# Value blocks of the last three key tiles moved from ahead of the loop into the first head pair's periods

## The chip, the cores and the metric

One Trainium2 chip runs the program on eight NeuronCores, each with its engines TensorE (PE), VectorE (DVE), ScalarE (ACT), GpSimd (POOL) and SyncE (SP), which issues the DMAs. The metric is the device time in microseconds of the slowest core. The engines run in order, each its own instruction stream, and meet only at semaphores.

## The reference

Two transformer-like layers on `x` of shape (2, 1024, 128). The change touches only the first attention, which is, for each batch row (1024 tokens, 16 heads of width 64):

```python
qkv = data @ W_qkv + b_qkv                     # data is the normalised x, (1024, 128)
q, k, v = qkv[:, :1024], qkv[:, 1024:2048], qkv[:, 2048:]    # each split into 16 heads of 64
scores = einsum('nqhd,nkhd->nhqk', q, k)
attention = softmax(scores / sqrt(64), axis=3)
out = einsum('nhql,nlhd->nqhd', attention, v) @ W_out + b_out
```

After it come a mixture of eight experts, a linear attention and a second mixture of experts, each with a layer norm and a residual.

## The kernel before

**Tiling.** Each core takes one batch row whole through the first attention (four cores do the same row, each with its own quarter first) and its quarter of it after the linear attention. The 16 heads are 8 pairs (`PAIRS`). A pair has two halves of 512 queries; a half has 8 key tiles of 128 keys (`KEY_TILES`). A unit `u` is one key tile of one half: `score(u)` writes the products of both heads into one of two PSUM buffers, ScalarE's `exponential(u)` (L668) turns them into probabilities in a ring of eight SBUF buffers, `weigh(u)` (L437) multiplies them with the values, and GpSimd (L1081) adds them up into `key_sum`.

**The loop.** A period `n` holds two units, so a half is four periods, a pair eight, and the whole attention 64. TensorE's order in a period is written out (L574 to L587): one pair of max products (`first`), `score(2n)`, `score(2n+1)`, a second pair of max products (`second`), the `early` items, then `weigh(2n-2)` and `weigh(2n-1)` (none in period 0), then the `late` items. `places(n)` (L119) says which items lie where. The max products (L370) go to the PSUM buffer `mx`; VectorE reduces each to maxima (L815), and the next pair of products waits for that reduction.

**Side work.** All early and late items share one PSUM bank, `misc`. `take(name)` makes TensorE wait until the item before it has been released through the semaphore `misc_free`. The items are: `kd` and `q` (keys and queries of the next pair, L346 to L348; ScalarE copies the leading part, VectorE makes the rest, L823 for `q`, L832 to L848 for `kd`, and VectorE releases the bank), `row` (the maxima as a row, L389), `v` (values of the second half of the heads, one key tile each), `sum` (L447), `proj` (the output projection, L474), `bias_row` (the value bias times W_out, eight float32 products recorded as sixteen, L516) and `bias_wide` (that row spread over the partitions, L522, which waits for `bias_made`).

**VectorE's order.** It is also written out (L978 to L995): in period `n` first the reduction of the period's first max products, then the rest of a `kd` or `q` that was late in period `n-1` (`behind_first`), then the second reduction, then this period's `early` items and its other `late` ones. An early `kd` is thus treated at the end of its own period.

**The head.** Ahead of the loop TensorE makes the first maxima (`find_first_max`, L370), the first queries and keys, and the values of the first half of the heads, `first_v(kt)` for all eight key tiles, in the two banks of `scores[1]`. ScalarE copies the first five (L657), VectorE the last three (L793). VectorE's `negate(0)` (L809) needs all eight first maxima. Then `shift_row(0)` (L389) and period 0 follow. `score(1)`, which overwrites `scores[1]`, waits for all eight copies. ScalarE's and VectorE's halves of `split_weights(1)` (L616, L760) make `w_hi` and `w_lo` for the next pair; `kd` of pair 1 in period 0 needs them.

Of the kernel before, what the change touches and what calls it, by code (L numbers as in the profile page):

```python
# [40 lines left out]
KEY_TILES = TOKENS // P  # L41
# [52 lines left out]
def wait(eng, sem, value):  # L94

    if value > 0:
        eng.wait_ge(sem, value)
# [22 lines left out]
def places(n):  # L120

    st, p = divmod(n, PERIODS)
    half = n // UNIT_PERIODS
    nxt = st < PAIRS - 1  # L130
    first, second, early, late = [], [], [], []
    if half + 1 < HALVES:
        i = 2 * (n % UNIT_PERIODS)
        first, second = [("max", half + 1, i)], [("max", half + 1, i + 1)]
    if p == 0:
        early = [("kd", st + 1, 0)] if nxt else []
        late = [] if st else [("bias_row", 0)]
    elif p == 1:
        early = [("sum", 2 * st - 1)] if st else []
        late = [("kd", st + 1, 1)] if nxt else []  # L140
    elif p == 2:
        late = [("q", st + 1, 0)] if nxt else []
    elif p == 3:
        early = [("proj", 2 * st - 2)] if st else []
        late = [("row", 2 * st + 1)]
    elif p == 4:
        early = [("v", 2 * st)] if st < PAIRS // 2 else []
    elif p == 5:
        early = [("sum", 2 * st)] if nxt else []
        late = [("q", st + 1, 1)] if nxt else [("token_sum", 2 * st)]  # L150
    elif p == 6:
        if not nxt:
            second = [("token_proj", 2 * st)]
        late = [("proj", 2 * st - 1)] if st else [("bias_wide", 0)]
    elif p == 7:
        early = [("v", 2 * st + 1)] if st < PAIRS // 2 else []
        late = [("row", 2 * st + 2)] if nxt else []
    return first, second, early, late
# [11 lines left out]
def attention(nc, m, s):  # L170
# [11 lines left out]
    with ExitStack() as ctx:  # L182
# [6 lines left out]
        bv_cols, bias_row = sb("bv_cols", [P, PAIRS]), sb("bias_row", [1, P])  # L189
# [9 lines left out]
        v = sb("v", [P, KEY_TILES, HEADS * HD])  # L199
# [35 lines left out]
        LAST = PAIRS - 1  # L235
        FIRST_MAXIMA = 2 * TILES
        NORMAL = HALVES - 2
        SCALAR_V = 5

        every = [places(n) for n in range(PAIRS * PERIODS)]  # L240
        in_mx, in_misc = {}, {}
# [73 lines left out]
        def tensor(pe):  # L315
# [40 lines left out]
            def first_v(kt):  # L356
                if kt == 0:
                    pe.wait_ge(s["wv_split"], 1)
                    pe.wait_ge(s["chain_lo"], 2)
                wait(pe, s["v_copied"], min(kt - 1, SCALAR_V))  # L360
                wait(pe, s["v_fetched"], kt - 1 - SCALAR_V)
                project_v(scores[1][:, kt % 2, :], kt, 0).then_inc(s["v_made"], 1)

            def max_pair(out, half, qt, kc):
# [28 lines left out]
            def score(u):  # L393

                half, kt = divmod(u, KEY_TILES)
                st, c = divmod(half, 2)
                out, b, tok = scores[u % 2], st % 2, slice(kt * P, (kt + 1) * P)
                wait(pe, s["exp_done"], u - 1)
                if u == 0:
                    pe.wait_ge(s["first_lo"], 3)  # L400
                    pe.wait_ge(s["first_free"], FIRST_MAXIMA)
                elif u == 1:
                    pe.wait_ge(s["v_copied"], SCALAR_V)
                    pe.wait_ge(s["v_fetched"], KEY_TILES - SCALAR_V)
                elif u == 4:
                    pe.wait_ge(s["first_lo"], 4)
                if st > 0:
                    if kt == 0:
                        taken(("q", st, c))
                    if kt % 4 == 0 and c == 0:  # L410
                        taken(("kd", st, kt // 4))
                restart = kt < 2
                lead, rest = keys[b][:, lead_tile(kt)], kd_lo[b][:, tok]
                for part, (k_part, queries) in enumerate(((lead, q_hi), (lead, q_lo), (rest, q_hi))):
                    for h in range(2):
                        last = nc.tensor.matmul(out[:, h, :], k_part[HALF[h], :], queries[b][HALF[h], C[c]],  # L416
                                                start=restart and part == 0, stop=not restart and part == 2,
                                                skip_group_check=True)
                if restart:
                    taken(("row", half))  # L420
                    for h in range(2):
                        last = nc.tensor.matmul(out[:, h, :], ones_row[HALF[h], :], shift[HALF[h], :],  # L422
                                                start=False, stop=True, skip_group_check=True)
                last.then_inc(s["scores_ready"], 1)

            def weigh(u):

                half, kt = divmod(u, KEY_TILES)
                st = half // 2
                pe.wait_ge(s["exp_done"], u + 1)  # L430
                if kt == 0:
                    wait(pe, s["raw_ready"], half)
                    if half == HALVES // 2:
                        taken(("v", KEY_TILES - 1))
                for h in range(2):
                    cols = slice(st * P + h * HD, st * P + (h + 1) * HD)
                    last = nc.tensor.matmul(pv[HALF[h], :], v[:, kt, cols], probs[:, u % RING, h, :],  # L437
                                            start=kt == 0, stop=kt == KEY_TILES - 1)
                last.then_inc(s["weighed"], 1)
# [61 lines left out]
            def beside(name):  # L501
# [17 lines left out]
                elif what == "bias_wide":  # L519
                    pe.wait_ge(s["bias_made"], 1)  # L520
                    out = take(name)
                    nc.tensor.matmul(out[:, 0:P], m.ones[0:1, :], bias_row[:, :], start=True, stop=True  # L522
                                     ).then_inc(s["misc_full"], 1)
                elif what == "v":
                    if name[1] == 0:
                        pe.wait_ge(s["wv_split"], 2)
# [39 lines left out]
            beside(("kd", 0, 1))  # L566
            first_v(4)
            find_first_max(7)
            for kt in range(SCALAR_V, KEY_TILES):
                first_v(kt)  # L570
            pe.wait_ge(s["filled"], 1)
            shift_row(0)

# [20 lines left out]
        def scalar(act):  # L594
# [81 lines left out]
            def fetch(name):  # L676
# [3 lines left out]
                    lead_q(name)  # L680
                elif what == "kd":
                    lead_k(name)
                elif what == "v":
                    nc.scalar.copy(v[:, name[1], C[1]], got(name)[:, :]).then_inc(s["misc_free"], 1)
                elif what == "row":
# [66 lines left out]
        def vector(dve):  # L752
# [33 lines left out]
            def chain_rest(k, d):  # L786
                dve.wait_ge(s["chain_hi"], k + 1)
                nc.vector.tensor_tensor(xT_lo[:, chain_cols(d)], turned_chain(d), xT_hi[:, chain_cols(d)].bitcast(F32),
                                        ALU.subtract).then_inc(s["chain_lo"], 1)

            def fetch_v(kt):
                dve.wait_ge(s["v_made"], kt + 1)
                nc.vector.tensor_copy(v[:, kt, C[0]], scores[1][:, kt % 2, :]).then_inc(s["v_fetched"], 1)  # L793

            def first_maximum(i):
                kc, qt = divmod(i, TILES)
# [174 lines left out]
            for i in range(3, FIRST_MAXIMA):  # L971
                first_maximum(i)
            negate(0)
            for kt in range(SCALAR_V, KEY_TILES):
                fetch_v(kt)
            split_weights(1)
            behind_first = []
            for n, (first, second, early, late) in enumerate(every):  # L978
# [1094 lines left out]
         "w_qkv1", "b_qkv1", "w_o1", "b_o1", "Wr", "W1", "b1", "W2", "b2"]  # L2073

SEMAPHORES = """
bias_made chain_hi chain_lo chain_normal chain_turned v_fetched cleared data_dve data_hi data_lo data_normal data_root
data_turned data_var eps_ready exp_done ffn_loaded filled first_free first_full first_ka first_lo ident0 ident_ready
inv_stored inv_sum_ready inverted k_lead ka_ready key_block_added keys_added last_inverted last_keys last_scaled misc_free misc_full
mx_free mx_full neg_max_ready normalised pair_loaded q_lead raw_ready scores_ready sum_cols_ready v_copied v_made
# [86 lines left out]
```

## Time and profile before

| what | value |
|---|---|
| median of 3 runs | 481.13 us (479.94 to 481.54) |
| the profiled execution, its own time | 482.55 us |
| its span, slowest core (core 2) | 480.7 us |
| spans of the other seven cores | 475.6 to 477.2 us |
| TensorE busy on core 2 | 451.4 us, 94% |
| GpSimd / VectorE / ScalarE busy | 66% / 60% / 51% |

The profile is of one execution. The span runs from the first to the last instruction of a core; the execution's own time is 1.85 us longer than the slowest span. The table above is from its page. The timelines give the start of each instruction on an engine, and in brackets how long the engine had been idle and who released it. Starts are therefore the surer numbers: the ends of matmuls are modelled, and a product's duration overlaps with the next one's start. All starts named below are of core 2 unless another core is named.

### The profile page before, as it was taken

How to read it: one execution, taken by the hardware profiler on the slowest of the kernel's cores; microseconds unless marked ns; L12 is line 12 of the kernel's file. 1: busy time of each engine (PE TensorE's matmuls, PEld its weight loads, DVE VectorE, ACT ScalarE, POOL GpSimd, SP SyncE). 2: the span in 40 equal slices, each digit the busy share in tenths (PEclk: the TensorE clock that was granted, in tenths of full speed). 3: DMA queues.
4: the chain of work that ended last, by engine and by line, in shares of the span. 5: the costliest groups of instructions: out<-in, count | busy, mean ns of one | idle time of the engine just before them, and what ended most of it. 6: DMA issues, size and time to landing. Idle time of an engine off the chain costs nothing.

```text
span 480.7 us, 7715 instructions; the slowest of 8 cores (475.6 to 480.7 us)
## 1 busy us (share of the span) xinstructions
PE 451.4 (94%) x2895; PEld 241.2 (50%) x2895; DVE 289.7 (60%) x566; ACT 245.6 (51%) x370; POOL 318.5 (66%) x188
## 2 busy tenths in 40 slices
PE   3979999999999999999999999999997999979995
PEld 1445444545455454544545454544464453525895
DVE  5674567646655664666576476655459446693433
ACT  3753556455544644564464554554544665412654
POOL 4345978889797897979889898889964936000000
PEclk9998999999999999999999999999999989989999
DMA  3200000211010110104111000100001900000000
GB/s 108 45 12 1 2 9 26 29 34 35 0 45 2 34 19 15 33 3 84 1 35 28 8 24 2 35 24 2 23 1 64 284 5 1 1 0 1 1 1 11
DMA packets 30936, 13.08 MB, mean 27 GB/s; under 512 B 17450, under 2 KB 27828, under 8 KB 30900
## 3 DMA queue, kind: packets, MB, share of 16 engines
q1 hardware_dynamic: 30900, 12.60, 11.4%
q8 instruction: 23, 0.38, 0.3%
q14 instruction: 13, 0.11, 0.1%
HBM read 12.34 MB, written 0.19 MB: 26 GB/s over the span
## 4 chain that ended last, share of the span: by engine, by line
PE 83%; DVE 11%; ACT 3%; POOL 1%; issue 1%; DMA 1%; SPq 0%; POOLq 0%; DVEq 0%
PE pv L437 25%; PE scores L416 15%; PE mx L370 10%; DVE maxima L815 3%; PE misc L474 3%; PE misc L346 3%; PE C_half L116 2%; PE misc L447 2%; PE misc L348 2%; PE scores L422 2%; PE misc L347 2%; PE A_half L1647 2%; PE B_half L1647 1%; PE B_half L1519 1%; DVE stats_half L1091 1%
## 5 line engine op out<-in xcount | busy, mean ns | idle before, releaser
L1081 POOL TENSOR_TENSOR key_sum<-key_sum,probs 128x1024 f32<-128x1024 f32 (+1 forms) x96 | 222.0, 2313 | 44.5 <-ACT probs L668 37.1
L815 DVE TENSOR_REDUCE maxima<-mx 128x2 f32<-128x1024 f32 x120 | 146.8, 1223 | 102.8 <-PE mx L370 102.7
L668 ACT ACTIVATE probs<-scores 128x1024 f32<-128x1024 f32 x128 | 124.3, 1023 | 65.6 <-PE scores L416 53.4
L437 PE MATMUL pv<-probs,v 128*64 128x512 f32 x512 | 123.6, 603 | 0.0
L437 PEld LDWEIGHTS pv<-probs,v 128*64 128x64 f32 x512 | 32.0, 136 | 55.0 <-issue 44.8
L370 PE MATMUL mx<-keys,q_hi 64*128 64x512 f32 x224 | 57.2, 507 | 0.7
L416 PE MATMUL scores<-q_hi,keys 64*128 64x512 f32 x256 | 54.0, 418 | 0.0
L416 PE MATMUL scores<-q_hi,kd_lo 64*128 64x512 f32 x256 | 50.6, 390 | 0.0
L416 PE MATMUL scores<-q_lo,keys 64*128 64x512 f32 x256 | 50.3, 389 | 0.0
L1081 POOL TENSOR_TENSOR key_sum<-probs 128x1024 f32<-128x1024 f32 (+1 forms) x16 | 37.3, 2332 | 7.9 <-ACT probs L668 7.9
L370 PEld LDWEIGHTS mx<-keys,q_hi 64*128 64x128 f32 x224 | 21.1, 184 | 38.6 <-DVE maxima L815 20.3
L416 PEld LDWEIGHTS scores<-q_hi,kd_lo 64*128 64x128 f32 x256 | 24.1, 184 | 5.6
L416 PEld LDWEIGHTS scores<-q_lo,keys 64*128 64x128 f32 x256 | 24.2, 185 | 5.2
L628 ACT ACTIVATE q_hi<-misc,b_qk 128x512 fp32r<-128x512 f32 x16 | 11.0, 689 | 30.5 <-PE misc L348 30.5
L416 PEld LDWEIGHTS scores<-q_hi,keys 64*128 64x128 f32 x256 | 24.4, 187 | 3.2 <-ACT probs L668 0.8
L686 ACT CAST shift<-misc 128x512 bf16<-128x512 f32 x16 | 9.4, 586 | 30.4 <-PE misc L389 30.4
L116 PE MATMUL C_half<-ident_bf 128*128 128x512 bf16 x71 | 18.7, 408 | 3.5 <-DVE own_shift L1122 3.0
L1065 POOL TENSOR_TENSOR heads_out<-raw,inv_sum 128x512 f32<-128x512 f32 x14 | 19.1, 1362 | 2.6 <-DMA inv_sum<-inv_sums 2.5
L674 ACT COPY raw<-pv 128x512 f32<-128x512 f32 x16 | 9.4, 588 | 19.5 <-PE pv L437 19.5
L474 PEld LDWEIGHTS misc<-w_out,heads_out 128*64 128x64 f32 x224 | 12.7, 137 | 7.5 <-issue 7.5
L474 PE MATMUL misc<-w_out,heads_out 128*64 128x128 f32 x224 | 15.0, 275 | 1.5 <-DVE q_lo L823 1.5
L346 PE MATMUL misc<-xT_hi,w_hi 128*128 128x512 f32 x32 | 16.3, 508 | 0.0
(342 smaller groups left out, 637.1 us busy)
## 6 DMA issues: line engine op xcount, KB each, us to landing
inv_sum<-inv_sums SPq DMA_DIRECT2D x28, 128.0 KB, 2.9
w_raw<-in_L_ffn_W_dram SPq DMA_DIRECT2D x8, 256.0 KB, 5.7
w<-in_L_ffn_W_dram SPq DMA_DIRECT2D x8, 256.0 KB, 7.1
w_raw<-in_L_attn_W_qkv_dram SPq DMA_DIRECT2D x8, 128.0 KB, 2.2
sum_cols<-row_sum SPq DMA_DIRECT2D x56, 1.0 KB, 1.7
x<-in_L_attn_data_dram SPq DMA_DIRECT2D x4, 128.0 KB, 4.0
probs<-in_L_attn_W_qkv_dram SPq DMA_DIRECT2D x2, 256.0 KB, 5.1
w_out<-in_L_attn_W_out_dram SPq DMA_DIRECT2D x1, 512.0 KB
```

The source lines that it names most:

```text
L116: nc.tensor.matmul(bank[:, 0:BANK], m.ident_bf[:, :], m.ident_bf[:, :].unsqueeze(1).broadcast_to([P, TILES, P]), start=True, stop=True)
L346: nc.tensor.matmul(out[:, :], w_hi[:, j, :], xT_hi[:, cols], start=True, stop=False)
L370: last = nc.tensor.matmul(out[:, h, :], q_hi[st % 2][HALF[h], tok], of, start=True, stop=True)
L416: last = nc.tensor.matmul(out[:, h, :], k_part[HALF[h], :], queries[b][HALF[h], C[c]], start=restart and part == 0, stop=not restart and p ...
L437: last = nc.tensor.matmul(pv[HALF[h], :], v[:, kt, cols], probs[:, u % RING, h, :], start=kt == 0, stop=kt == KEY_TILES - 1)
L474: last = nc.tensor.matmul(out[HALF[j], t * P:(t + 1) * P], heads_out[:, tok], w_out[:, half // 2, :], start=True, stop=True)
L628: nc.scalar.activation(q_hi[st % 2][:, C[c]], ps[:, :], ACT.Identity, bias=b_qk[:, st, 0:1]).then_inc(s["q_lead"], 1)
L668: nc.scalar.activation(probs[:, u % RING, :, :], scores[u % 2][:, :, :], ACT.Exp, scale=HD ** -0.5).then_inc(s["exp_done"], 1)
L815: nc.vector.tensor_reduce(maxima[:, i // 2, :, i % 2], mx[:, :, :], X, ALU.max).then_inc(s["mx_free"], 1)
L1065: nc.gpsimd.tensor_tensor(heads_out[:, :], raw[:, :], inv_sum[:, :], ALU.mult).then_inc(s["normalised"], 1)
L1081: nc.gpsimd.tensor_tensor(key_sum[half % 2][:, heads, :], old, probs[:, u % RING, heads, :], ALU.add).then_inc(s["keys_added"], 1)
L1647: last = nc.tensor.matmul(EOUT1[e % 2][:, t * P:(t + 1) * P], hidden1[c][:, t * P:(t + 1) * P], w2[:, e, c, :], start=c == 0 and t == 0, s ...
```

## The change

- The loop ahead of the first period that made the value blocks of key tiles 5, 6 and 7 goes away on TensorE, and with it VectorE's three copies (`fetch_v`) and their semaphore.
- The three blocks become items `("first_v", 5)`, `("first_v", 6)` and `("first_v", 7)`, early in periods 1, 2 and 3 of the first pair. They go to `misc`, and ScalarE copies them out (at the place of early items, after the period's exponentials).
- `weigh(u)` of key tiles 5, 6 and 7 in the first half waits for the item's release.
- `bias_row` moves from late in period 0 to early in period 6 (the seventh period), where `bias_wide` stays late.

```diff
--- before.py
+++ after.py
@@ -134,14 +134,14 @@
         first, second = [("max", half + 1, i)], [("max", half + 1, i + 1)]
     if p == 0:
         early = [("kd", st + 1, 0)] if nxt else []
-        late = [] if st else [("bias_row", 0)]
     elif p == 1:
-        early = [("sum", 2 * st - 1)] if st else []
+        early = [("sum", 2 * st - 1)] if st else [("first_v", 5)]
         late = [("kd", st + 1, 1)] if nxt else []
     elif p == 2:
+        early = [] if st else [("first_v", 6)]
         late = [("q", st + 1, 0)] if nxt else []
     elif p == 3:
-        early = [("proj", 2 * st - 2)] if st else []
+        early = [("proj", 2 * st - 2)] if st else [("first_v", 7)]
         late = [("row", 2 * st + 1)]
     elif p == 4:
         early = [("v", 2 * st)] if st < PAIRS // 2 else []
@@ -151,6 +151,7 @@
     elif p == 6:
         if not nxt:
             second = [("token_proj", 2 * st)]
+        early = [] if st else [("bias_row", 0)]
         late = [("proj", 2 * st - 1)] if st else [("bias_wide", 0)]
     elif p == 7:
         early = [("v", 2 * st + 1)] if st < PAIRS // 2 else []
@@ -235,7 +236,7 @@
         LAST = PAIRS - 1
         FIRST_MAXIMA = 2 * TILES
         NORMAL = HALVES - 2
-        SCALAR_V = 5
+        FIRST_V = 5
 
         every = [places(n) for n in range(PAIRS * PERIODS)]
         in_mx, in_misc = {}, {}
@@ -357,8 +358,7 @@
                 if kt == 0:
                     pe.wait_ge(s["wv_split"], 1)
                     pe.wait_ge(s["chain_lo"], 2)
-                wait(pe, s["v_copied"], min(kt - 1, SCALAR_V))
-                wait(pe, s["v_fetched"], kt - 1 - SCALAR_V)
+                wait(pe, s["v_copied"], kt - 1)
                 project_v(scores[1][:, kt % 2, :], kt, 0).then_inc(s["v_made"], 1)
 
             def max_pair(out, half, qt, kc):
@@ -400,8 +400,7 @@
                     pe.wait_ge(s["first_lo"], 3)
                     pe.wait_ge(s["first_free"], FIRST_MAXIMA)
                 elif u == 1:
-                    pe.wait_ge(s["v_copied"], SCALAR_V)
-                    pe.wait_ge(s["v_fetched"], KEY_TILES - SCALAR_V)
+                    pe.wait_ge(s["v_copied"], FIRST_V)
                 elif u == 4:
                     pe.wait_ge(s["first_lo"], 4)
                 if st > 0:
@@ -428,6 +427,8 @@
                 half, kt = divmod(u, KEY_TILES)
                 st = half // 2
                 pe.wait_ge(s["exp_done"], u + 1)
+                if half == 0 and kt >= FIRST_V:
+                    taken(("first_v", kt))
                 if kt == 0:
                     wait(pe, s["raw_ready"], half)
                     if half == HALVES // 2:
@@ -521,6 +522,8 @@
                     out = take(name)
                     nc.tensor.matmul(out[:, 0:P], m.ones[0:1, :], bias_row[:, :], start=True, stop=True
                                      ).then_inc(s["misc_full"], 1)
+                elif what == "first_v":
+                    project_v(take(name), name[1], 0).then_inc(s["misc_full"], 1)
                 elif what == "v":
                     if name[1] == 0:
                         pe.wait_ge(s["wv_split"], 2)
@@ -566,8 +569,6 @@
             beside(("kd", 0, 1))
             first_v(4)
             find_first_max(7)
-            for kt in range(SCALAR_V, KEY_TILES):
-                first_v(kt)
             pe.wait_ge(s["filled"], 1)
             shift_row(0)
 
@@ -680,6 +681,8 @@
                     lead_q(name)
                 elif what == "kd":
                     lead_k(name)
+                elif what == "first_v":
+                    nc.scalar.copy(v[:, name[1], C[0]], got(name)[:, :]).then_inc(s["misc_free"], 1)
                 elif what == "v":
                     nc.scalar.copy(v[:, name[1], C[1]], got(name)[:, :]).then_inc(s["misc_free"], 1)
                 elif what == "row":
@@ -788,10 +791,6 @@
                 nc.vector.tensor_tensor(xT_lo[:, chain_cols(d)], turned_chain(d), xT_hi[:, chain_cols(d)].bitcast(F32),
                                         ALU.subtract).then_inc(s["chain_lo"], 1)
 
-            def fetch_v(kt):
-                dve.wait_ge(s["v_made"], kt + 1)
-                nc.vector.tensor_copy(v[:, kt, C[0]], scores[1][:, kt % 2, :]).then_inc(s["v_fetched"], 1)
-
             def first_maximum(i):
                 kc, qt = divmod(i, TILES)
                 dve.wait_ge(s["first_full"], i + 1)
@@ -971,8 +970,6 @@
             for i in range(3, FIRST_MAXIMA):
                 first_maximum(i)
             negate(0)
-            for kt in range(SCALAR_V, KEY_TILES):
-                fetch_v(kt)
             split_weights(1)
             behind_first = []
             for n, (first, second, early, late) in enumerate(every):
@@ -2073,7 +2070,7 @@
          "w_qkv1", "b_qkv1", "w_o1", "b_o1", "Wr", "W1", "b1", "W2", "b2"]
 
 SEMAPHORES = """
-bias_made chain_hi chain_lo chain_normal chain_turned v_fetched cleared data_dve data_hi data_lo data_normal data_root
+bias_made chain_hi chain_lo chain_normal chain_turned cleared data_dve data_hi data_lo data_normal data_root
 data_turned data_var eps_ready exp_done ffn_loaded filled first_free first_full first_ka first_lo ident0 ident_ready
 inv_stored inv_sum_ready inverted k_lead ka_ready key_block_added keys_added last_inverted last_keys last_scaled misc_free misc_full
 mx_free mx_full neg_max_ready normalised pair_loaded q_lead raw_ready scores_ready sum_cols_ready v_copied v_made
```

## Rows read from the trace of the kernel before

**Rows 1.** The page, part 1: busy time, share of the span, instructions
```profile
PE 451.4 (94%) x2895; PEld 241.2 (50%) x2895; DVE 289.7 (60%) x566; ACT 245.6 (51%) x370; POOL 318.5 (66%) x188
```

**Rows 2.** Cores: span and mean granted clock of TensorE
```profile
core 2: 480.7 us, clock 0.989
core 3: 476.3 us, clock 0.991
```

**Rows 3.** TensorE timeline, core 2, head: start, duration (us), line, operation
```profile
26.66 0.50 PE L370 MATMUL scores<-first_keys,q_hi 64*128 64x512 f32 x2
...
30.40 0.41 PE L389 MATMUL misc<-ident_bf,neg_max 128*64 128x128 bf16 x8
```

**Rows 4.** All-engine timeline, core 2, head: VectorE's negation, GpSimd's value weights
```profile
28.46 0.19 DVE L809 TENSOR_REDUCE neg_max<-maxima 128x8 bf16<-128x16 f32 x1
...
29.03 1.29 POOL L1025 TENSOR_TENSOR wv_lo<-probs,wv_hi 128x512 fp32r<-128x512 f32 x1 [0.52 <-ACT wv_hi L620]
```

**Rows 5.** TensorE timeline, core 2, period 0
```profile
32.77 0.59 PE L370 MATMUL mx<-first_keys,q_hi 64*128 64x512 f32 x2
...
36.35 3.53 PE L516 MATMUL misc<-w_out,bv_cols 128*1 128x128 f32 x16 [2.10 <-DVE keys L848]
39.81 0.50 PE L370 MATMUL mx<-first_keys,q_hi 64*128 64x512 f32 x2
```

**Rows 6.** VectorE, core 2, period 0: last operation on the key block
```profile
35.79 0.41 DVE L848 TENSOR_TENSOR keys<-misc,keys 128x256 fp32r<-128x256 f32 x1
```

**Rows 7.** TensorE timeline, core 3, the same stretch
```profile
29.06 0.41 PE L389 MATMUL misc<-ident_bf,neg_max 128*64 128x128 bf16 x8
...
35.01 1.91 PE L516 MATMUL misc<-w_out,bv_cols 128*1 128x128 f32 x16 [2.10 <-DVE keys L848]
36.85 0.50 PE L370 MATMUL mx<-first_keys,q_hi 64*128 64x512 f32 x2
```

**Rows 8.** Windows, core 2: stretch, length, busy (x count) by engine, PEclk, DMA
```profile
36.00:38.00 2.00, 1.65 (x8) 0.99 (x9) 0.21 (x1) 0.00 (x0) 0.61 (x1) 0.57 0.03 8
...
39.81:44.84 5.03, 5.03 (x30) 2.40 (x29) 2.78 (x4) 1.94 (x2) 2.55 (x2) 1.00 0.00 0
44.84:49.85 5.01, 5.01 (x28) 2.39 (x27) 3.71 (x5) 2.53 (x3) 4.72 (x3) 1.00 0.00 0
49.85:54.20 4.35, 4.35 (x34) 2.25 (x34) 3.23 (x4) 2.63 (x3) 4.21 (x2) 1.00 0.00 0
65.07:69.60 4.53, 4.53 (x28) 2.23 (x27) 3.15 (x4) 2.92 (x4) 3.83 (x2) 1.00 0.01 0
```

**Rows 9.** The page, part 5: the costliest VectorE group
```profile
L815 DVE TENSOR_REDUCE maxima<-mx 128x2 f32<-128x1024 f32 x120 | 146.8, 1223 | 102.8 <-PE mx L370 102.7
```

**Rows 10.** VectorE timeline, core 2, periods 2 and 3
```profile
47.12 0.87 DVE L848 TENSOR_TENSOR keys<-misc,keys 128x256 fp32r<-128x256 f32 x2
...
51.54 0.74 DVE L823 SCALAR_TENSOR_TENSOR q_lo<-misc,b_qk,q_hi 128x512 fp32r<-128x512 f32 x1
```

**Rows 11.** TensorE timeline, core 2, periods 3 and 7: maxima and weighing
```profile
51.68 0.50 PE L370 MATMUL mx<-first_keys,q_hi 64*128 64x512 f32 x2
52.11 1.94 PE L437 MATMUL pv<-probs,v 128*64 128x512 f32 x8
...
71.41 0.50 PE L370 MATMUL mx<-keys,q_hi 64*128 64x512 f32 x2
...
72.74 1.94 PE L437 MATMUL pv<-probs,v 128*64 128x512 f32 x8
```

**Rows 12.** Waits of TensorE, whole span: us in total, times, longest
```profile
PE misc L474 <- DVE q_lo L823: 1.5, 6, 0.3
```

**Rows 13.** One line's instructions, L760: duration ns min/median/max
```profile
L760 DVE TENSOR_TENSOR w_lo<-w_raw,w_hi x7: 415/1169/1809, 31.1 to 284.1; 128x256 fp32r<-128x256 f32 x7
```

**Rows 14.** Timelines of GpSimd and TensorE: key sums, and their first use
```profile
42.15 15.00 POOL L1081 TENSOR_TENSOR key_sum<-key_sum,probs 128x1024 f32<-128x1024 f32 x6 [5.54 <-ACT probs L668]
...
61.73 0.64 PE L447 MATMUL misc<-key_sum,ones 128*32 128x256 f32 x8
```

## The prediction

> **What bounds the kernel now.** I read the views in this order. The page's busy times: TensorE works for 94% of the span, the next engine for 66% [rows 1]. So work of TensorE that is moved costs the same elsewhere, and only its idle time can be won. The cores: core 2 is slowest by 3.5 us and more, so I looked at what it has that core 3 hasn't [rows 2]. Then TensorE's timeline from the last first maxima to period 4, on both cores, and beside it VectorE's, for the order in which it answers. The periods 1 to 3 are full: the windows show TensorE busy for the whole of 5.03, 5.01 and 4.35 us [rows 8]. Ahead of them lie the gaps.
>
> In the head the last first max products start at 26.66 and the row of maxima at 30.40 [rows 3]. In between lie the three value blocks that the change moves. The row itself needs only the negation, which ended at 28.65 [rows 4]. In period 0 TensorE then idles 2.10 us for the bank `misc`, which VectorE releases at 36.20 [rows 5, 6], and only then come the bias products. On core 2 they take 3.53 us, on core 3 1.91 us [rows 5, 7]: the granted clock of core 2 was 0.57 there [rows 8], mostly the lower level of 1.2 GHz, after that idle stretch. Core 3 had the same stretch and kept its clock. From the row to period 1 it is 39.81 - 30.40 = 9.41 us on core 2 and 36.85 - 29.06 = 7.79 us on core 3 [rows 3, 5, 7]; the slow clock cost core 2 1.62 us.
>
> **The head.** With the three blocks gone, the row starts when the negation is done: 28.65 and about 0.1 for the signal (the bank's release to the bias products took 36.35 - 36.20 = 0.15) [rows 4 to 6], say 28.75. That is 1.65 us earlier than 30.40. What is late next is the chain of the eighth maximum and the negation, which nothing in the change touches. TensorE idles there for about 1.6 us that it now fills. The three copies on VectorE go too; they were beside other work and are worth nothing by themselves.
>
> **Period 0 without the bias products.** The second max products of period 0 come 32.77 - 30.40 = 2.37 us after the row [rows 3, 5], so at 31.12. The next pair must wait for their reduction: in period 3 the second pair follows the first at 51.68 - 49.85 = 1.83 us, of which 1.22 is the reduction [rows 8, 9, 11]. So period 1 starts at 32.95, where it was 39.81. Gained so far, the head included: 6.86 us on core 2, and 6.86 - 1.62 = 5.24 us on a core whose clock held.
>
> **The wait behind the key block in period 1 (new).** VectorE treats the early `kd` before the first reduction of period 1. That rest ended at 36.20 [rows 6] and moves with the head to 34.55. The reduction then ends at 35.77, and TensorE's second max products start at about 35.87 rather than at 32.95 + 1.83 = 34.78. Behind them on TensorE are queued the value block, the weighing and `kd`. This is 1.09 us of idle that the bias products covered before.
>
> **The value blocks.** A period with a value block has 72.74 - 71.41 = 1.33 us from the second max products to the weighing, one without 52.11 - 51.68 = 0.43 [rows 11]. A block costs 0.90 us, three cost 2.70, all on the path, since these periods have no idle time [rows 8]. ScalarE is half idle [rows 1], and its copies have the weighing's 1.9 us [rows 11] to finish before the next user of the bank; I put them at nothing. If that cover were gone, up to 0.6 us a block would show.
>
> **The waits for `misc` in periods 2, 3 and 6 (new).** An early item now follows a late `kd` or `q`, without the weighing in between. In period 2 VectorE ends the rest of `kd` at 47.99 [rows 10]; TensorE could start the block at 44.84 + 1.83 + 0.43 = 47.10 [rows 8, 11]. With 0.1 for the signal it waits 0.99 us. In period 3 the rest of `q` ends at 52.28 [rows 10], the block could start at 52.11 [rows 11]: 0.27 us. In period 6 `bias_row` stands behind `q` in the same way; the later pairs' projections behind `q` wait 1.5 us in 6 cases, so 0.25 us [rows 12]. Behind each of these waits the weighing and the late item are queued, and the next period.
>
> **The bias products in period 6.** At full clock 36.85 - 35.01 = 1.84 us [rows 7]. Period 6 has no idle time, 4.53 of 4.53 us busy [rows 8], so all of it is on the path. VectorE's two short operations on the row lie beside the weighing; `bias_wide` comes behind it. Cover: nothing on VectorE is late there.
>
> **Other engines.** GpSimd's key sums of the first half ended at 57.15, and `sum` read them at 61.73 [rows 14]. After the change they start earlier by more than the periods do. No queue of SyncE is passed but the second pair load's wait for `w_lo`, which comes earlier. From period 7 on all is as before, only shifted.
>
> **Sum.** Costs: 1.09 + 2.70 + 0.99 + 0.27 + 0.25 + 1.84 = 7.14 us. A core whose clock held: -5.24 + 7.14 = +1.9 us. Core 2 of the profile: -6.86 + 7.14 = +0.3 us. The signal time of 0.1 is uncertain by half of itself at four places; with 0.06 it is +1.7 and +0.1. I take +1.8 and +0.2. Bounds: a block is three products against the weighing's eight in 1.9 us [rows 11], so at least 0.7 us, which takes 0.6 off the three; ScalarE late with each copy would add up to 1.8.
>
> Against its own time of 482.55 us the profiled execution would come to about 482.75. The median of the runs shown, 481.13, is 1.4 lower. The metric is the slowest core, so it matters whether that one had the slow bias products. The three runs differ by 1.6 us, just the price of them, so I take the fastest, 479.94, as free of it, and the median as not. Then 479.94 + 1.8 = 481.7, and 481.13 + 0.2 = 481.3. The forecast is **481.5 us**, chance 0.50, its own range 480.7 to 482.2.
>
> **Rivals.**
> 1. The slowest core's clock had held in the median run. Then nothing is given back and it is 481.13 + 1.8 = 482.9 us. For it: seven of eight cores lose nothing there. Against: the spread of the runs. Chance 0.20.
> 2. Slower by a clock drop in a new place: TensorE now idles 1.6 us ahead of the row and then 1.1 and 1.0 us. If core 2's drop returns, at 1.62 us, on the core that sets the end, it is 481.5 + 1.6 = 483.1 us. It decides as soon as the gap is taken as idle as the 2.10 us one was. Against: each gap is shorter than that. Chance 0.13. The Trainium skill, "TensorE: Matmul & The Clock Gate", section "What's actually happening", states that the gate's default is the slow state and that activity releases it, at a moment that differs from run to run; the trace agrees, as core 2 dropped to 0.57 behind the gap [rows 8] and core 3 did not [rows 7].
> 3. Slower by VectorE's `w_lo` (L760). It moves from after the copies to right behind the negation, at 28.7, and GpSimd's `wv_lo` starts at 29.03 for 1.29 us [rows 4]. The seven instances of L760 take 0.42 to 1.81 us [rows 13]. If GpSimd comes first, `w_lo` ends at about 30.7, the first reduction of period 0 about a microsecond late, and period 1 some 0.9 us late: 482.4 us. Chance 0.07. It would stand behind 0.3 us of lead for VectorE. The Trainium skill, "SBUF — State Buffer", section "SBUF: two separate sides", calls the port pair of the two engines an exclusive lock held for the whole instruction by whichever starts first; the spread of L760 agrees, and its rule gives VectorE the first turn here.
> 4. Faster: the waits of periods 1 and 2 don't arise, as TensorE runs less far ahead of VectorE than reckoned. That takes off 1.09 + 0.99 = 2.1 us: 479.4 us. VectorE's fixed order speaks against it. Chance 0.10.
>
> **From these to the numbers.** A measurement here can tell some 0.3% (1.44 us) from no change, so faster is under 479.7 and slower over 482.6. Slower: most of rival 1, of rival 2, a part of rival 3 and the forecast's upper edge, 0.30. Faster: most of rival 4, 0.08. Within: 0.62. The range leaves out most of rival 4 and the far end of rivals 1 and 2: 480.0 to 483.2.
>
> **What the profile after would show.** The row of maxima follows the negation at once. Period 0 to period 1 is 4.2 us from the row. TensorE idles about 1.1 us in period 1 for VectorE's maxima, 1.0 us in period 2 for VectorE's L848, 0.3 in period 3 and 0.25 in period 6 for L823. The bias products take 1.9 us in period 6 on all cores. Period 7 starts about where it did on core 2 and 1.8 us later on a core such as core 3. The forecast is wrong if the slow clock is found elsewhere on the slowest core, or if the late starts of its inputs differ, which no edit of the change touches.

## The result

The changed kernel takes 482.18 us (median of 19 runs), the kernel before 481.57 beside it (19 runs). The ratio is 1.0016, interval 1.0008 to 1.0023: about 0.8 us slower by the ratio (0.6 by the two medians), which lies inside the 0.3% that I had called no change. It is small, and its sign is clear.

The page and the cores of the profile after (answering to [rows 1, 2]):

```profile
span 480.6 us, 7716 instructions; the slowest of 8 cores (477.4 to 480.6 us)
...
PE 451.3 (94%) x2895; PEld 241.0 (50%) x2895; DVE 286.3 (60%) x563; ACT 247.0 (51%) x373; POOL 317.9 (66%) x188
```
```profile
core 0: 480.5 us, clock 0.990
...
core 3: 479.0 us, clock 0.992
core 4: 480.6 us, clock 0.988
...
core 7: 480.4 us, clock 0.988
```

TensorE does the same work in the same span as in the profile before, but the slowest core is no longer alone: cores 0, 4, 5 and 7 lie at 480.1 to 480.6 us, and even the fastest has 477.4, where most cores before had 476 to 477.

TensorE's timeline of core 3, whose clock held (answering to [rows 3, 5 to 7, 10 to 12]):

```profile
25.05 0.50 PE L370 MATMUL scores<-first_keys,q_hi 64*128 64x512 f32 x2
27.15 0.41 PE L389 MATMUL misc<-ident_bf,neg_max 128*64 128x128 bf16 x8 [1.60 <-DVE neg_max L808]
...
31.41 0.50 PE L370 MATMUL mx<-first_keys,q_hi 64*128 64x512 f32 x2 [0.42 <-DVE maxima L814]
...
34.13 0.50 PE L370 MATMUL mx<-first_keys,q_hi 64*128 64x512 f32 x2 [0.84 <-DVE maxima L814]
...
41.41 0.50 PE L353 MATMUL misc<-wv_hi,xT_hi 128*128 128x512 f32 x1 [0.89 <-DVE keys L847]
...
47.55 0.50 PE L353 MATMUL misc<-wv_hi,xT_hi 128*128 128x512 f32 x1 [0.16 <-DVE q_lo L822]
...
63.95 1.91 PE L517 MATMUL misc<-w_out,bv_cols 128*1 128x128 f32 x16 [0.25 <-DVE q_lo L822]
...
67.66 0.48 PE L523 MATMUL misc<-bias_row,ones 1*128 1x128 f32 x2
...
73.31 0.50 PE L370 MATMUL mx<-keys,q_hi 64*128 64x512 f32 x2
```

Every gap stands where it was forecast: 1.60 us ahead of the row for the negation, 0.42 and 0.84 for maxima around period 1, 0.89 for the key block's rest, 0.16 for `q`, 0.25 ahead of the bias products. I measure the whole as one **stretch**, from the start of the last first max products (`scores<-first_keys,q_hi`) to the start of period 8's first max products. Here it is 73.31 - 25.05 = 48.26 us. The same core before:

```profile
25.32 0.50 PE L370 MATMUL scores<-first_keys,q_hi 64*128 64x512 f32 x2
...
71.88 0.50 PE L370 MATMUL mx<-keys,q_hi 64*128 64x512 f32 x2
```

That is 46.56 us. The cores of a profile agree within 0.15 us, apart from a second level some 1.6 us higher. The exception are the value blocks moved alone, where every core has a drop and the cores with one lie 0.3 us apart:

```
kernel                                     stretch on eight cores, us         cores one drop higher
before                                     46.48 to 46.56                     core 2: 48.17
changed                                    48.25 to 48.30                     cores 4, 5, 7: 49.84 to 49.88
values moved alone (two profiles)          (none without a drop)              one drop, 14 cores: 50.08 to 50.37; two drops, 2 cores: 51.93, 51.99
bias moved alone                           46.01 to 46.09 (two profiles)      none of 16
before, gap of period 0 filled             46.48 to 46.54                     none
changed, gap of the head filled            48.24 to 48.31 (three profiles)    none of 24
changed, bias in bank pv, period 0         47.25 to 47.27                     cores 5, 7: 48.82
changed, keys behind the maximum           47.99 to 48.03                     cores 1, 2, 3, 5, 7: 49.56 to 49.59
before, bias in bank pv, period 0          44.27 to 44.41                     none
same, and two value blocks in the gap      43.91 to 43.95                     none
```

On core 4 of the changed kernel the slow clock stands right behind the head's gap. In the windows the granted clock is the third number from the end, here 0.71 and 0.50:

```profile
25.97 0.50 PE L370 MATMUL scores<-first_keys,q_hi 64*128 64x512 f32 x2
28.07 0.41 PE L389 MATMUL misc<-ident_bf,neg_max 128*64 128x128 bf16 x8 [1.59 <-DVE neg_max L808]
...
33.91 0.50 PE L370 MATMUL mx<-first_keys,q_hi 64*128 64x512 f32 x2 [0.43 <-DVE maxima L814]
```
```profile
28.00:30.00 2.00, 1.93 (x18) 1.21 (x20) 1.32 (x2) 0.84 (x2) 1.28 (x1) 0.71 0.30 66
30.00:32.00 2.00, 2.00 (x14) 1.30 (x12) 0.18 (x1) 1.02 (x1) 0.00 (x0) 0.50 0.13 13
```

From the row to period 1 it took 33.91 - 28.07 = 5.84 us, against 31.41 - 27.15 = 4.26 on core 3.

In some executions cores were slowed behind 375 us whatever the kernel was: times, ratios and counts of cores leave these out, and the runs below that had few others are judged by the stretch, which lies ahead of that, while their expected times stay unchecked.

### The profile page after: what moved, and what is told of

The parts are those of the page before. It is cut to its first block, busy times and chain, and to the rows that moved or that the text cites. A ratio compares the mean times of both kernels' runs of the same rounds, so it can differ in the third digit from the quotient of the medians.

```text
span 480.6 us, 7716 instructions; the slowest of 8 cores (477.4 to 480.6 us)
## 1 busy us (share of the span) xinstructions
PE 451.3 (94%) x2895; PEld 241.0 (50%) x2895; DVE 286.3 (60%) x563; ACT 247.0 (51%) x373; POOL 317.9 (66%) x188
## 4 chain that ended last, share of the span: by engine, by line
PE 82%; DVE 13%; ACT 2%; issue 1%; DMA 1%; SPq 0%; DVEq 0%
PE pv L438 25%; PE scores L415 14%; PE mx L370 9%; DVE maxima L814 4%; PE misc L475 3%; PE misc L347 3%; PE misc L448 2%; PE scores L421 2%; PE C_half L116 2%; PE misc L349 2%; PE misc L348 2%; PE A_half L1644 2%; PE B_half L1644 1%; DVE stats_half L1088 1%; PE B_half L1516 1%; DVE q_lo L822 1%
```

## The experiments

The stretch comes from the traces; where a ratio of times is given, it is against the kernel before, run beside it.

**Each half of the change alone.** The change without the bias move:

```diff
     if p == 0:
         early = [("kd", st + 1, 0)] if nxt else []
+        late = [] if st else [("bias_row", 0)]
...
-        early = [] if st else [("bias_row", 0)]
```

> Only the value blocks move; the bias products stay late in period 0. Theory (the sum of the prediction): the head gives back 1.65 us, the three blocks cost 0.90 each and their waits for misc some 0.99 + 0.2 us, and the gap of 2.1 us ahead of the bias products stays: a core whose clock holds is 2.2 us slower than before, and there are now two gaps (1.6 and 2.1 us) behind which the slow clock can come. Time about 2.2 us (0.45%) above the kernel before, up to 3.8 if the slowest core meets it twice. Rival: value blocks are hidden in the periods, and it was the bias products that cost: then 1.65 us faster than before.

The windows of core 0, which dropped once, and behind them those of core 1, which dropped twice:

```profile
32.00:36.00 4.00, 3.29 (x18) 1.90 (x18) 0.60 (x3) 0.00 (x0) 0.96 (x1) 0.64 0.00 0
36.00:40.00 4.00, 4.00 (x23) 2.36 (x25) 2.74 (x4) 2.53 (x3) 1.52 (x1) 0.93 0.00 0
...
28.00:32.00 4.00, 4.00 (x21) 2.27 (x21) 1.23 (x1) 1.74 (x3) 1.06 (x1) 0.57 0.18 37
32.00:36.00 4.00, 1.90 (x10) 1.07 (x9) 2.37 (x4) 1.61 (x3) 2.35 (x1) 0.87 0.00 0
36.00:40.00 4.00, 4.00 (x27) 2.50 (x24) 1.29 (x3) 0.26 (x1) 0.00 (x0) 0.70 0.00 0
```

All eight cores lost the clock at least once, and the stretch is 50.08 to 51.99 us, 3.5 us or more over before. A second profile gave the same:

> The changed kernel with the bias products back in period 0, a second time. Theory: two gaps, ahead of the row and ahead of the bias products, and every core drops at least once (50.1 to 52.0 us from the last first maxima to period 8, against 46.5 before): 2.2 us by the sum and 1.6 or more for the clock, over a kernel before whose slowest core has mostly one drop of its own: 1.005 to 1.009. Rival (value blocks hidden in the periods): 0.997.

Stretch 50.11 to 51.93 us, again all eight cores. So the values are not hidden. The sum gives 46.5 + 2.2 = 48.7 without a drop and 50.3 with one, where the 14 cores with one drop lay (50.08 to 50.37). No core shows the path without a drop.

The bias move without the values:

```diff
     if p == 0:
         early = [("kd", st + 1, 0)] if nxt else []
-        late = [] if st else [("bias_row", 0)]
...
     elif p == 6:
+        early = [] if st else [("bias_row", 0)]
```

> The kernel before with only the bias products moved to period 6. Theory: from the row to period 1 it is 4.2 us instead of 7.8 on a core whose clock holds (-3.6), period 1 has the wait behind the key block (+1.1), period 6 the products and their wait (+2.1): -0.4 us on such a core. The gap of 2.1 us is gone and the head has only its two short waits, so the slow clock does not come: the slowest core gains up to 1.6 us more. Time 0.4 to 2.0 us below the kernel before (0.9958 to 0.999). Rival (the clock has no part in which core is slowest): 0.4 us below, no more. Rival (values hidden, bias products dear): 1.8 us or more slower than before.

> The kernel before with only the bias products moved to period 6, a second time, beside the other three. Theory: 46.05 us from the last first maxima to period 8 on all cores, against 46.5 before and 48.2 where the clock drops; no core drops; time 0.4 to 2.0 us below before. Rival (the clock has no part): 0.4 us below and no more.

In both profiles all cores have 46.01 to 46.09 us, 0.46 less than before, as the sum had it, and none dropped. Core 3 of the second:

```profile
24.98 0.50 PE L370 MATMUL scores<-first_keys,q_hi 64*128 64x512 f32 x2
...
28.70 0.41 PE L389 MATMUL misc<-ident_bf,neg_max 128*64 128x128 bf16 x8
...
32.96 0.51 PE L370 MATMUL mx<-first_keys,q_hi 64*128 64x512 f32 x2 [0.42 <-DVE maxima L815]
...
35.68 0.50 PE L370 MATMUL mx<-first_keys,q_hi 64*128 64x512 f32 x2 [0.81 <-DVE maxima L815]
```

Time 0.9955 of before (0.9940 to 0.9971) in the second run, 2.2 us faster, a little more than the 0.4 to 2.0 expected. Of these the path explains 0.46; the rest fits the drop that no longer comes. None of 72 cores took 479 us or more, against 37 of 168 of the kernel before beside it. The bias half of the change is a gain, and the value half costs, by difference, 1.75 + 0.46 = 2.2 us of path.

**The two gaps filled.** In the kernel before, ahead of the bias products, and in the changed kernel, ahead of the row:

```diff
                 elif what == "bias_row":
+                    keep_warm(nc, m, pv, 8)
                     pe.wait_ge(s["w_out_loaded"], 48)
```

> The kernel before with eight matmuls on the identity, whose result nobody reads, in the gap of 2.1 us ahead of the bias products. Theory: they fit in the gap (1.8 us), so the stretch from the last first maxima to period 8 stays 46.5 us on all eight cores and none has the 48.2 us that core 2 of the kernel before had; the slowest core, and so the time, loses up to 1.6 us: 0.9967 to 0.999 of before. Rival (which core drops has nothing to do with the gap): some cores again at 48.2 us, and the time as before.

The stretch was 46.48 to 46.54 on all cores, and the time 0.9972 of before (0.9956 to 0.9988). Work that nobody needs, put into an idle stretch, made the kernel 1.35 us faster. That is what it comes to if the slowest core of the kernel before usually carries the drop of 1.6 us. The spans say so too: with the gap filled none of 88 cores took 479 us or more, against the 37 of 168 without.

```diff
             find_first_max(7)
+            keep_warm(nc, m, pv, 6)
             pe.wait_ge(s["filled"], 1)
```

> The changed kernel with six matmuls on the identity, whose result nobody reads, in the gap of 1.6 us ahead of the row of maxima. Theory: they fit in the gap, so no core whose clock holds is slower by over 0.1 us; the slow clock that cores 4, 5 and 7 of the changed kernel had behind this gap does not come, and the slowest core gains most of 1.6 us: 0.9968 to 0.9985 of the changed kernel, so at or up to 1 us below the kernel before. Rival (the slow clock is not set off by this gap, or the slowest core is slow for its inputs' arrival): as the changed kernel, 1.0016 of before, with some cores at 0.5 to 0.6 of the clock around 28 to 32 us as before.

> The changed kernel with its head gap filled by six matmuls whose result nobody reads, a second time, now for the time as well. Theory: 48.29 us from the last first maxima to period 8 on all cores as in its first profile, and none at 49.85; the slowest core is then 1.8 us slower than the kernel before with its own gap filled (ratio 0.9972), which makes 0.9972 + 1.8/481.5 = 1.001 of before, and under the changed kernel's 1.0016. Rival (the drop has no part in the time): 1.0016.

> The changed kernel with its head gap filled by six matmuls whose result nobody reads, for the time. Theory: no core drops in the head, so against the changed kernel (1.0016 of before) most of a drop's 1.6 us on the slowest core is gone: 0.9985 to 1.001 of before. Rival (the drop has no part in the time): 1.0016.

On all 24 cores of the three profiles the stretch was 48.24 to 48.31 us and the clock held. The time, from the third, is 1.0012 of before (0.9996 to 1.0028). I had expected 0.9985 to 1.001 of before, and ahead of the first of these runs 0.9968 to 0.9985 of the changed kernel, which 1.0012 against 1.0016 is not. It is a miss by the median, and the interval reaches into both readings. The slow cores stayed as well: 28 of 96 took 479 us or more, 56 of 152 in the changed kernel. By these numbers the head's gap is a small part of what the slowest core of the changed kernel loses; the interval allows a larger one. The slowest core of that profile was one whose clock had held in the head:

```profile
core 5: 480.8 us, clock 0.992
...
core 7: 478.5 us, clock 0.992
```
```profile
26.72 0.50 PE L370 MATMUL scores<-first_keys,q_hi 64*128 64x512 f32 x2
...
363.44 1.10 PE L463 MATMUL misc<-ones,key_sum 128*64 128x1 f32 x32 [0.51 <-issue]
```
```profile
25.48 0.50 PE L370 MATMUL scores<-first_keys,q_hi 64*128 64x512 f32 x2
...
362.16 1.10 PE L463 MATMUL misc<-ones,key_sum 128*64 128x1 f32 x32 [0.51 <-issue]
```

Core 5 reached the last first maxima 1.24 us after core 7, and from the last token sums (L463), which end the attention, to its end it took 480.8 - 363.44 = 117.4 us against 478.5 - 362.16 = 116.3. In the changed kernel's profile core 0, whose clock had held in the head, is slow behind the attention too, 480.5 - 361.82 = 118.7 us from there, against 480.6 - 364.23 = 116.4 on core 4, which had dropped:

```profile
361.82 1.10 PE L463 MATMUL misc<-ones,key_sum 128*64 128x1 f32 x32 [0.51 <-issue]
```
```profile
364.23 1.10 PE L463 MATMUL misc<-ones,key_sum 128*64 128x1 f32 x32 [0.51 <-issue]
```

The granted clock behind the attention goes with this time on all 24 cores of three profiles (changed, changed with its gap filled, before with its gap filled). On eight cores it was under 1.00 between 385 and 390 us (0.59 on core 0 of the changed kernel, 0.79 on core 5 here), and they took 117.3 to 118.7 us from the token sums. On twelve it was low between 370 and 380 us instead, 116.1 to 116.5 us. Four held it from 365 to 400 us, 115.3 to 115.9 us. What sends a core to the one or the other is open, and in the profiles of the kernel before and of the bias moved alone (second) three cores of sixteen fall outside: two that held took 117.2 and 117.0 us, and one low between 365 and 375 us took 117.7. In the profile of the kernel before with its gap filled, the late drop fell on the four cores that had reached the token sums first (359.04 to 359.52 us), where it set nothing; here it fell on the two last.

So a core can lose time in the head or at the end, and taking one chance away shows less in the slowest of eight than its 1.6 us.

**The bias products in a free bank.** The changed kernel with the products late in period 0, into `pv`, which nothing uses before the first weighing:

```diff
-        early = [] if st else [("bias_row", 0)]
...
-                    out = take(name)
...
-                        last = nc.tensor.matmul(out[0:1, 0:P], ...
+                        last = nc.tensor.matmul(pv[0:1, 0:P], ...
...
-                    last.then_inc(s["misc_full"], 1)
+                    last.then_inc(s["bias_full"], 1)
...
+                if n == 0:
+                    beside(("bias_row", 0))
+                if n == 1:
+                    pe.wait_ge(s["bias_made"], 1)
...
                 for name in second:
                     fetch(name)
+                if n == 1:
+                    fetch(("bias_row", 0))
```

> The changed kernel with the bias products in period 0 after all, but in the bank pv, which is free there, so that they need not wait for misc: they fill the gap that the bank's wait left. Theory: period 1 starts 1.84 - 0.42 = 1.4 us later than in the changed kernel, the wait of 0.8 to 1.1 us behind the key block in period 1 is covered, and period 6 is 2.1 us shorter: 1.6 us less than the changed kernel on every core; the head's gap and its slow clock stay. Time about 1 us below the kernel before (0.998), 481.57 + 0.77 - 1.6. Rival (the products cost their 1.84 us wherever they stand): as the changed kernel.

The stretch was 47.25 to 47.27 us, 1.0 less than the changed kernel, where I had 1.6. The timeline of core 6 names the missing 0.6:

```profile
31.03 1.91 PE L515 MATMUL pv<-w_out,bv_cols 128*1 128x128 f32 x16
...
36.70 1.94 PE L437 MATMUL pv<-probs,v 128*64 128x512 f32 x8 [0.60 <-DVE bias_row L915]
```

The weighing waits for VectorE's addition of the bias, which I had put behind the second reduction of period 1. The idea holds for the path, and the order on VectorE has to go with it. The expected time, 0.998 of before, is not shown: the two times that count are 482.79 and 482.84 us, with none of the kernel before beside them.

The same in the kernel before, values left in the head, with VectorE's addition right behind the key block's rest:

> The kernel before, value blocks and all in the head, with one edit: the bias products go to the bank pv in period 0 and fill the gap ahead of them. VectorE adds the bias right behind the key block's rest, so that the weighing does not wait for it. Theory: from the row to period 1 it is 5.6 us instead of 7.8, period 1 has no wait behind the key block, period 6 is untouched: 44.3 us from the last first maxima to period 8 on all cores (2.2 less than before), and no gap over 0.6 us, so no drop of the clock. Time 2.2 to 3.8 us below before (0.992 to 0.9955). Rival (products cost their 1.84 us wherever they stand): 46.1 us as with the bias in period 6.

```profile
31.87 1.91 PE L514 MATMUL pv<-w_out,bv_cols 128*1 128x128 f32 x16
33.71 0.51 PE L369 MATMUL mx<-first_keys,q_hi 64*128 64x512 f32 x2
...
35.54 0.50 PE L369 MATMUL mx<-first_keys,q_hi 64*128 64x512 f32 x2
```

No wait is left there: products from 31.87, period 1 at 33.71, its second max products 1.83 later. Stretch 44.27 to 44.41, time 0.9948 of before (0.9925 to 0.9970).

**The value blocks in the gap that they left.** As the run before, and then the blocks of tiles 5 and 6 in the head, into `pv` and `mx[:, 0, :]`, copied by ScalarE. `w_lo` comes behind the first reduction of period 0, and ScalarE copies the row of maxima ahead of its two splits of weights, the second of which moves into period 0:

```diff
             find_first_max(7)
+            first_v(5)
+            pe.wait_ge(s["first_free"], 7)
+            first_v(6)
             pe.wait_ge(s["filled"], 1)
             shift_row(0)
+            pe.wait_ge(s["v_copied"], HEAD_V)
...
     elif p == 1:
-        early = [("sum", 2 * st - 1)] if st else [("first_v", 5)]
+        early = [("sum", 2 * st - 1)] if st else [("first_v", 7)]
```

> As the run before, and the value blocks of key tiles 5 and 6 stand in the gap ahead of the row of maxima, in the banks pv and mx, which are free there; that of key tile 7 is early in period 1. Theory: the row comes 2.1 us after the last first maxima (3.74 before), 5.8 us to period 1, 5.9 us for period 1 with its block (5.0 before), the rest as before: 46.5 - 1.65 - 2.0 + 0.9 = 43.75 us on all cores, and no gap left, so no drop. Time 2.7 to 4.3 us below before, 0.5 us below the run with the values in the head. Rival (ScalarE's two more copies come late and hold up max products and shift): the row to period 1 is 6.5 us or more, no better than that run.

```profile
24.84 0.50 PE L373 MATMUL scores<-first_keys,q_hi 64*128 64x512 f32 x2
25.27 0.50 PE L355 MATMUL pv<-wv_hi,xT_hi 128*128 128x512 f32 x1
...
26.09 0.40 PE L355 MATMUL mx<-wv_hi,xT_hi 128*128 128x512 f32 x1
...
26.93 0.41 PE L392 MATMUL misc<-ident_bf,neg_max 128*64 128x128 bf16 x8
27.62 0.50 PE L373 MATMUL mx<-first_keys,q_hi 64*128 64x512 f32 x2 [0.27 <-ACT v L668]
...
31.04 1.91 PE L519 MATMUL pv<-w_out,bv_cols 128*1 128x128 f32 x16
32.88 0.50 PE L373 MATMUL mx<-first_keys,q_hi 64*128 64x512 f32 x2
```

Two blocks now lie between the last first maxima and the row, which still comes at 2.09 us. The max products of period 0 wait 0.27 us for ScalarE's copies, which makes 5.95 us to period 1 instead of 5.8. Stretch 43.91 to 43.95 us, time 0.9930 of before (0.9909 to 0.9952), 477.39 us: 3.4 us faster than the kernel before, and the fastest version of all.

**VectorE's order in period 1.** The changed kernel, with the early key block's rest behind the first reduction:

```diff
-                behind_first = [name for name in late if name[0] in ("kd", "q")]
+                behind_first = [name for name in (early + late if n == 0 else late) if name[0] in ("kd", "q")]
```

> The changed kernel with VectorE's order in period 1 turned round: first the reduction, then the rest of the early key block. Theory: the second max products of period 1 no longer wait (they come 1.83 us after the first, 2.72 before), but the value block behind them then waits for misc until the key block's rest is done, about 3.0 us after the period's start instead of 3.15: 0.15 us gained of 0.84. Rival (the wait of period 1 can be taken out by order alone): 0.8 us gained, period 1 at 5.95 us.

```profile
30.95 0.50 PE L370 MATMUL mx<-first_keys,q_hi 64*128 64x512 f32 x2 [0.42 <-DVE maxima L814]
...
33.83 0.50 PE L353 MATMUL misc<-wv_hi,xT_hi 128*128 128x512 f32 x1 [0.56 <-DVE keys L847]
```

The wait for the maxima is gone, and the block now waits 0.56 us for the keys: stretch 48.0 us, 0.27 less than the changed kernel, where I had 0.15. Five of the eight cores dropped in the head, and the one time that counts, 483.36 us beside 481.77 and 481.91 of the kernel before, shows no gain. VectorE has both to do, and order alone only chooses which one TensorE waits for.

## Why the prediction came out as it did

**The sum.** On core 3, gains, from the last first maxima to period 1: 3.74 + 7.79 = 11.53 us before, 2.10 + 4.26 = 6.36 after, so 5.17 (forecast 5.24). Costs: period 1 grew by 1.79 (forecast 1.09 + 0.90), period 2 by 1.86 (0.99 + 0.90), period 3 by 1.13 (0.27 + 0.90), period 6 by 2.14 (1.84 + 0.25). Together 6.92 against 7.14. Each term was right within 0.2 us, and the path grew by 48.27 - 46.52 = 1.75 us (the middle of the cores that held), where 1.8 was forecast. The term most off is the wait behind the key block in period 1, 0.89 us rather than 1.09: on core 3 VectorE's reduction began at 32.86 us, 0.08 ahead of the reported end of the key block's rest (32.94), and TensorE started 0.06 after the reduction's end (34.07), where I had 0.1. The blocks cost 0.90 us each, and ScalarE's copies nothing.

**Who carried the drop before.** That the median run's slowest core had the slow bias products was taken from a spread of three runs. The kernel before with its gap filled is 0.9972 of before and has no core at 479 us or more, so it was so, and rival 1 falls. But the drop was not all that made core 2 slow in the profile before: of its 4.4 us over core 3, 1.34 were there at the last first maxima already (26.66 against 25.32), and 1.4 came behind the token sums, where its granted clock was 0.79 between 385 and 390 us and core 3's was 1.00.

**The step that failed** is that the drop counted as given back in full, 1.62 us on the slowest core, with the argument against rival 2 that each new gap is shorter than the old one of 2.10 us and so would not set off a drop. A gap of 1.60 us in the head did so on 3 of 8 cores in the profile after. The waits of 0.84 and 0.89 us set off none on the 24 cores whose head gap was filled. And with that gap filled the slowest core kept most of its loss, in the profile with a drop behind the attention, which the prediction did not reckon with. The two kernels with their gaps filled, 0.9972 and 1.0012 of before, lie 0.0040 or 1.9 us apart, which agrees with the path's 1.75 within their intervals. The drop was thus worth 1.35 us in the kernel before, and the head's drop some 0.2 us in the changed one (1.0016 against 1.0012), with intervals that allow anything from none to 1 us. Of 1.62 us only 1.75 - 0.77 = 1.0 came back, and rival 2's full 1.6 on top did not come either. Where the remaining loss comes from is shown only as far as the clock behind the attention goes with it.

The forecast of 481.5 lay 0.7 us under the measured 482.18. Of these 0.44 are the base, as three runs had a median of 481.13 and nineteen one of 481.57. That it came so near is in part luck: it was set in the middle of two cases.

In the changed kernel and in the one with VectorE's order turned, the eight cores that dropped had reached the last first maxima at 25.10 to 25.97 us, and the eight that held at 24.10 to 25.66. The Trainium skill, "TensorE: Matmul & The Clock Gate", section "What's actually happening", says that the gate follows how busy the engine has recently been, and that the moment of a switch varies with where the kernel's first matmul happens to land. The traces agree in part: the late cores drop more often, but the two groups overlap.

**Rival 3** did not come: `w_lo` took 0.41 to 0.42 us on all eight cores, right behind the negation and 0.46 to 0.48 us ahead of GpSimd's `wv_lo`. **Rival 4** did not come either: VectorE's fixed order held TensorE up in both periods.

## What to carry to other kernels

An idle stretch of TensorE is worth filling only by work that doesn't need the resource the engine is waiting for: the bias products, which waited for the bank `misc`, cost their whole 1.84 us and a wait at either of their places, and 0.5 us once they went to a bank that was free (period 1 starts 5.62 - 4.26 = 1.36 later than without them, less the wait of 0.89 that they cover). Moving work out of an idle stretch into full periods is a loss of that work, plus the waits that its new neighbours bring, and both can be read off the timeline before. Count a clock drop as a risk of every gap in a list, and not as bound to the place where one profile shows it.

## What the runs showed of the hardware that I had not expected

The gap's length alone does not decide the drop in the head. Behind the same 2.10 us gap one of eight cores dropped in the kernel before and all eight where a gap of 1.59 us stood some 4 us ahead of it (two profiles, granted clock 0.64 to 0.79 over 32 to 36 us on seven cores of the first). Seven cores of the first also came out of the 2.10 us gap earlier, at 32.70 to 33.41 us where the kernel before has 34.01 to 36.35, and no run parts the two. Up to period 8 a drop costs about the same over the bias products or over the scores: 48.17 - 46.52 = 1.65 us before, 49.86 - 48.27 = 1.59 after, 48.82 - 47.26 = 1.56 with the products in `pv`. Behind the attention the time goes with the place of the drop: by the averages, cores low between 370 and 380 us lie 0.7 us above those that held, and cores low between 385 and 390 us 1.9.
